# A transformer kernel on one core: the prologue's work in another order, and each batch's lower stack loaded in two pieces ahead of the second parts' stores

### What is the reference?

```python
# layer 0: t is the condition, 8 x 64
h = ada_rmsnorm(x, t, attn_gamma_w, attn_beta_w)          # gamma = t @ gamma_w.T, beta = t @ beta_w.T
q, k, v = split(h @ W_q.T), split(h @ W_k.T), split(h @ W_v.T)   # 16 heads of 16
o = softmax(scale * q @ k.T) @ v
x = x + (t @ attn_alpha_w.T) * (o @ W_o.T)
h = ada_rmsnorm(x, t, ffn_gamma_w, ffn_beta_w)
x = x + (t @ ffn_alpha_w.T) * (silu(h @ gate_w.T) * (h @ hidden_w.T) @ out_w.T + out_b)
# layer 1
u = rmsnorm(x) * (t @ norm_w.T + 1) @ up_w.T
g = act_quant(u_value * gelu(u_gate))                     # 8 bits, per token
x = x + g @ weight_quant(down_w).T                        # ternary weights
```

### What was edited?

In the prologue, the loads of W_o, gate, hidden and out weights are issued right behind x's, each with a semaphore of its own, ahead of the rest of the condition's weights. Nine of the 13 weight groups are transposed and split before the maxima begin (three after x's transposes, five after k's first projection, one after q's second), and four beside the first maxima; they use other PSUM banks. The tables of the remaining conditions move from step 14 to steps 22 to 25, with two copies on ScalarE instead of VectorE. The low parts of the q, k, v weights are spread over the steps, and VectorE makes the second low half of the first normed batch instead of GpSimd. K's first stack (four heads) is issued by ScalarE, behind the fourth q/k piece's copy; SyncE issues q's stack as soon as q's first store has landed. In every later batch, the lower stack comes in two pieces of four heads with a semaphore each, issued before the second parts' stores instead of after them; the fourth shift goes ahead of v's load.

The diff, cut to its core:

```diff
@@ -86,7 +86,12 @@
-    Z_REST, Z_WEIGHTS = 14, 15
+    Z_REST = 22
+    W_TURN = {T_XT1: (0, 3), T_QK[1]: (3, 8), T_QK[2]: (8, 9)}
+    W_HI = {T_HH1: (0, 3), T_QK[1] + 2: (3, 8), T_QK[3] + 1: (8, 9)}
+    W_LO = {T_HH1: (0, 3), T_QK[1] + 2: (3, 8), T_QK[3] + 2: (8, 9)}
+    for n in range(4):
+        W_TURN[T_MAX + n] = W_HI[T_MAX + n] = W_LO[T_MAX + n] = (9 + n, 10 + n)
@@ -213,6 +218,7 @@
         wbank = gen + [pvb]
+        first_bank = [smb[0], pvb, smb[1], stb[0], stb[1], smb[0], pvb, smb[1], stb[0], pvb, gen[1], gen[0], gen[2]]
         up_bank = smb + stb
@@ -330,6 +336,12 @@
+        def stack_part(eng, st, which, parts, b, tile, h0, h1, name):
+            for g, part in enumerate(parts):
+                eng.dma_start(st[g * DH:(g + 1) * DH, tile * HT + h0:tile * HT + h1, :],
+                              parts_d[bass.ds(b, 1), which, part, tile * P + h0 * DH:tile * P + h1 * DH, :].rearrange("o (h d) t -> d (o h) t", d=DH)).then_inc(s[name], 16)
@@ -341,30 +353,34 @@
             sp.dma_start(xa[:, :, :], rows_of(x, 0)).then_inc(s["xa_load"], 16)
+            sp.wait_ge(s["xa_load"], 16)
+            sp.dma_start(raw_o, w["W_o"].rearrange("(r p) i -> p r i", p=P)).then_inc(s["raw_o_load"], 16)
+            for i, n in enumerate(("gate", "hidden")):
+                sp.dma_start(raw_gh[:, KF * i:KF * i + KF, :], w[f"{n}_w"].rearrange("(r p) i -> p r i", p=P)).then_inc(s[f"raw_{n}_load"], 16)
+            sp.dma_start(raw_out, w["out_w"].rearrange("(r p) i -> p r i", p=P)).then_inc(s["raw_out_load"], 16)
             for i, n in enumerate(KINDS[NFIRST:]):
...
             sp.dma_start(obrow[:, :], w["out_b"].rearrange("(o d) -> o d", o=1).broadcast_to([B, D])).then_inc(s["ob_load"], 16)
-            sp.dma_start(raw_o, w["W_o"].rearrange("(r p) i -> p r i", p=P)).then_inc(s["raw_o_load"], 16)
-            for i, n in enumerate(("gate_w", "hidden_w")):
-                sp.dma_start(raw_gh[:, KF * i:KF * i + KF, :], w[n].rearrange("(r p) i -> p r i", p=P)).then_inc(s["raw_ffn_load"], 16)
-            sp.dma_start(raw_out, w["out_w"].rearrange("(r p) i -> p r i", p=P)).then_inc(s["raw_ffn_load"], 16)
...
-                need_sp("st_mm", 2 * STEPS, b - 1, HT * 4 * (tile + 1))
-                pieces = ((0, HT, f"stack{tile}_ld"),)
-                if b == 0 and tile == 0:
-                    sp.wait_ge(s["qkv_t"], len(WG_QKV))
-                    pieces = ((0, GROUP, "stack_first"), (GROUP, HT, "stack0_ld"))
+                pieces = ((0, GROUP, "stack_first"), (GROUP, HT, "stack0_ld")) if tile == 0 else ((0, HT, "stack1_ld"),)
                 for h0, h1, name in pieces:
+                    need_sp("st_mm", 2 * STEPS, b - 1, 4 * (tile * HT + h1))
                     for st, which, parts in ((qst, 0, Q_PARTS), (kst, 1, K_PARTS)):
-                        for g, part in enumerate(parts):
-                            sp.dma_start(st[g * DH:(g + 1) * DH, tile * HT + h0:tile * HT + h1, :],
-                                         parts_d[bass.ds(b, 1), which, part, tile * P + h0 * DH:tile * P + h1 * DH, :].rearrange("o (h d) t -> d (o h) t", d=DH)).then_inc(s[name], 16)
+                        stack_part(sp, st, which, parts, b, tile, h0, h1, name)
+            def first_stack():
+                sp.wait_ge(s["qkv_t"], len(WG_QKV))
+                sp.wait_ge(s["parts0_st"], 16)
+                stack_part(sp, qst, 0, Q_PARTS, 0, 0, 0, GROUP, "stack_first")
+                stack_part(sp, qst, 0, Q_PARTS, 0, 0, GROUP, HT, "stack0_ld")
+                sp.wait_ge(s["parts1_st"], 16)
+                stack_part(sp, kst, 1, K_PARTS, 0, 0, GROUP, HT, "stack0_ld")
@@ -427,28 +443,31 @@
                 if i == -1:
-                    stack(0, 0)
+                    first_stack()
                 if here:
...
                 if prep:
+                    if i != -1:
+                        stack(nxt, 0)
                     store_parts(nxt, 2)
                     store_parts(nxt, 3)
-                    if i != -1:
-                        stack(nxt, 0)
                     need_sp("v_h", TT // 2, nxt, TT // 2)
                     sp.dma_start(v_d[bass.ds(nxt, 1), :, :, :, :].rearrange("o p t h w -> p (o t h w)"), v3[:, :, :, :]).then_inc(s["v_st"], 16)
-                    if i == -1:
-                        sp.wait_ge(s["cw2_t"], 1)
-                        sp.wait_ge(s["wt_t"], 1)
+                if here:
+                    shift(i, 3)
+                if prep and i != -1:
                     v_load(nxt, 0)
+                if i == -1:
+                    stack(0, 1)
+                    sp.wait_ge(s["cw2_t"], 1)
+                    sp.wait_ge(s["wt_t"], 1)
+                    v_load(0, 0)
+                if prep:
+                    shift(nxt, 0)
                 if i == -1:
...
                     sp.dma_start(alpha_d, arow[:, :]).then_inc(s["alpha_stored"], 16)
-                if here:
-                    shift(i, 3)
-                if prep:
-                    shift(nxt, 0)
+                if here and prep:
                     stack(nxt, 1)
@@ -518,7 +537,7 @@
             def h_lo(b, i, h):
-                for k in range(KD):
+                for k in range(1 if (b, i) == (0, 1) else KD):
                     need(pool, f"hh{i}", KD, b, k + 1)
@@ -612,6 +631,12 @@
+            def other_tables():
+                act.wait_ge(s["cw2_t"], 1)
+                act.copy(x1_flat[0:C, 0:(NSC - NFIRST) * D], core_flat[0:C, 2 * S:2 * S + (NSC - NFIRST) * D]).then_inc(s["cw2_tc"], 1)
+                act.copy(cwT_rows, pvb[0:C, :]).then_inc(s["cw2_tc"], 1)
@@ -675,6 +700,9 @@
                             qk_high(b, j)
+                            if b == 0 and j == 3:
+                                act.wait_ge(s["parts1_st"], 16)
+                                stack_part(act, kst, 1, K_PARTS, 0, 0, 0, GROUP, "stack_first")
                     for j, t in enumerate(T_V):
@@ -696,11 +724,13 @@
                         split_hi(WG_QKV, "qkv_t", "qkv_hi", qkv_bank)
-                    if i == -1 and 0 <= z - Z_WEIGHTS < len(WG):
-                        split_hi(WG, "wt_t", "wt_hi", wbank, z - Z_WEIGHTS, z - Z_WEIGHTS + 1)
                     for b in at(z, T_HH1):
...
                         h_hi(b, 1, hp)
+                    if i == -1 and z in W_HI:
+                        split_hi(WG, "wt_t", "wt_hi", first_bank, *W_HI[z])
+                    if i == -1 and z == Z_REST + 1:
+                        other_tables()
                     for b in at(z, T_SQ2):
@@ -769,15 +799,12 @@
-                dve.wait_ge(s["cw2_t"], 1)
-                dve.tensor_copy(x1_flat[0:C, 0:(NSC - NFIRST) * D], core_flat[0:C, 0:(NSC - NFIRST) * D]).then_inc(s["cw2_tc"], 1)
-                dve.tensor_copy(cwT_rows, core_flat[0:C, (NSC - NFIRST) * D:(NSC - NFIRST + 2) * D]).then_inc(s["cw2_tc"], 1)
                 dve.wait_ge(s["tab2_mm"], 1)
...
                 dve.wait_ge(s["row_mm"], 1)
-                dve.tensor_copy(arow[:, 0:2 * D], pvb[0:B, :]).then_inc(s["row_copy"], 1)
+                dve.tensor_copy(arow[:, 0:2 * D], gen[0][0:B, :]).then_inc(s["row_copy"], 1)
                 dve.wait_ge(s["row_copy"], 1)
@@ -936,12 +963,18 @@
                             dve.tensor_copy(cur[:, 0, :].unsqueeze(2), table[:, :, bass.ds(b, 1)]).then_inc(s["cur_set"], 1)
+                        if i == -1:
+                            split_lo(WG_QKV, "qkv_hi", "qkv_lo", qkv_bank, 0, 1)
                         xnorm(b, 1, xa)
                         if i == -1:
-                            split_lo(WG_QKV, "qkv_hi", "qkv_lo", qkv_bank)
+                            split_lo(WG_QKV, "qkv_hi", "qkv_lo", qkv_bank, 1, 2)
                     for b in at(z, T_H1):
...
                         affine(b, 1, 0, 1, 0)
+                        if i == -1:
+                            split_lo(WG_QKV, "qkv_hi", "qkv_lo", qkv_bank, 2, 3)
+                            dve.wait_ge(s["hh1"], KD)
+                            dve.tensor_tensor(hp[1][:, 1, :], h32[:, 1, :], hp[0][:, 1, :].bitcast(F32), ALU.subtract).then_inc(s["hl1"], 1)
                     for c in range(2):
@@ -957,12 +990,12 @@
                             qk_rest(b, j)
-                    if i == -1 and z == Z_REST:
+                    if i == -1 and z in W_LO:
+                        split_lo(WG, "wt_hi", "wt_lo", first_bank, *W_LO[z])
+                    if i == -1 and z == Z_REST + 3:
                         other_tables()
...
                         dve.wait_ge(s["tab2_copy"], 2)
-                    if i == -1 and 0 <= z - Z_WEIGHTS < len(WG):
-                        split_lo(WG, "wt_hi", "wt_lo", wbank, z - Z_WEIGHTS, z - Z_WEIGHTS + 1)
                     if i == B - 1 and z in Z_TERN:
@@ -1077,33 +1110,46 @@
...
+            def other_tables(step):
+                rest_t, rows_t = core_flat[0:C, 2 * S:4 * S], pvb[0:C, :]
+                if step == 0:
+                    pe.wait_ge(s["cond2_load"], 16 * (len(KINDS) - NFIRST))
```

(54 more changed lines are left out.)

### What did one profiled run look like?

The page is one execution under the profiler, slowest core; times in us unless marked ns, Lnnn a source line. Parts: engine busy times, 40 slices in busy tenths (PEclk is TensorE's granted clock), DMA queues, the critical chain, the costliest instruction groups (busy, mean ns, idle before and its releaser), DMA issues.

```text
span 1166.2 us, 19073 instructions
## 1 busy us (share of the span) xinstructions
PE 1057.0 (91%) x6775; PEld 728.6 (62%) x6775; DVE 793.7 (68%) x1617; ACT 556.7 (48%) x1242; POOL 302.8 (26%) x372
## 2 busy tenths in 40 slices
PE   5779689998998999899999989997998999899997
PEld 4424135774675577467556746753776788788775
DVE  2676468668767856876785687667645886567775
ACT  2346356456645645664665556455553322222221
POOL 2302003221321322232132113211222444233331
PEclk9779789999999999999999999999998999999998
DMA  6463452624616261561626145251111111002111
GB/s 216 144 110 75 89 88 88 115 29 104 128 48 107 75 127 20 107 129 54 105 67 135 19 91 119 64 104 58 39 55 50 55 55 42 27 29 73 55 50 37
DMA packets 87965, 92.69 MB, mean 79 GB/s; under 512 B 10448, under 2 KB 85208, under 8 KB 86848
## 3 DMA queue, kind: packets, MB, share of 16 engines
q1 hardware_dynamic: 87056, 90.70, 34.4%
q10 hardware_dynamic: 816, 0.79, 0.2%
HBM read 61.68 MB, written 29.78 MB: 78 GB/s over the span
## 4 chain that ended last, share of the span: by engine, by line
PE 74%; DVE 13%; issue 5%; DMA 3%; POOL 2%; ACT 2%; SPq 1%; POOLq 0%; ACTq 0%; DVEq 0%
PE gen L1054 29%; PE core L1054 13%; PE pvb L1157 10%; PE core L1131 8%; PE core L1145 7%; DVE negmax L818 6%; PE gen L1365 2%; DVE xn L794 1%; PE pvb L1357 1%; PE gen L1112 1%; DMA v_d<-v 1%; ACT xn L617 1%; DMA shift_d<-shift 1%; POOL stat L518 1%; DMA xa<-in_x_dram 1%
## 5 line engine op out<-in xcount | busy, mean ns | idle before, releaser
L818 DVE TENSOR_REDUCE negmax<-core 128x1 f32<-128x512 f32 x512 | 338.2, 685 | 190.6 <-PE core L1131 189.6
L629 ACT ACTIVATE p<-core 128x512 f32<-128x512 f32 x512 | 278.2, 597 | 165.8 <-PE core L1145 163.5
L1131 PE MATMUL core<-kst,qst 96*128 96x512 bf16 x512 | 197.1, 403 | 44.7 <-DVE negmax L818 28.9
L1054 PE MATMUL gen<-hs,wgh 128*128 128x256 f32 x1536 | 219.9, 293 | 8.9 <-DVE a L872 8.9
L1054 PEld LDWEIGHTS gen<-hs,wgh 128*128 128x128 f32 x1536 | 195.6, 189 | 27.6 <-DVE a L872 13.2
L1054 PE MATMUL core<-wup,hp 128*128 128x512 f32 x768 | 193.2, 401 | 0.5 <-POOL hp L581 0.5
L538 POOL TENSOR_TENSOR a<-a 128x256 fp32r<-128x256 f32 x128 | 94.1, 735 | 329.8 <-ACT a L647 329.8
L1145 PE MATMUL core<-qst,kst 99*128 99x512 bf16 x512 | 160.1, 394 | 2.8 <-DMA qst<-shift_d 2.8
L1054 PEld LDWEIGHTS core<-wup,hp 128*128 128x128 f32 x768 | 141.2, 190 | 29.2 <-issue 0.9
L1131 PEld LDWEIGHTS core<-kst,qst 96*128 96x128 bf16 x512 | 46.9, 98 | 166.2 <-DVE negmax L818 79.5
L1157 PE MATMUL pvb<-p,vst 128*32 128x512 f32 x1024 | 129.8, 626 | 0.0
(11 more groups left out here) (151 smaller groups left out, 1181.3 us busy)
## 6 DMA issues: line engine op xcount, KB each, us to landing
parts_d<-qk SPq DMA_DIRECT2D x32, 384.0 KB, 2.6
qst<-parts_d SPq DMA_DIRECT2D x90, 128.0 KB, 4.7
kst<-parts_d SPq DMA_DIRECT2D x90, 128.0 KB, 8.1
v_d<-v SPq DMA_DIRECT2D x8, 1024.0 KB, 11.2
vst<-v_d SPq DMA_DIRECT2D x16, 512.0 KB, 5.7
xa<-in_x_dram SPq DMA_DIRECT2D x8, 512.0 KB, 5.1
xr<-in_x_dram SPq DMA_DIRECT2D x8, 512.0 KB, 3.9
x_d<-x SPq DMA_DIRECT2D x8, 512.0 KB, 6.1
```

The costliest lines, as they stand in the source:

```text
L629: act.activation(p32[:, ring(b, m), k * S:(k + 1) * S], stb[k], ACT.Exp, scale=SCALE).then_inc(s["exp_"], 1)
L818: dve.tensor_reduce(negmax[:, n // TT, n % TT:n % TT + 1], smb[n % 2], AX_X, ALU.max, negate=True).then_inc(s["smax"], 1)
L1054: last = pe.matmul(out_, l, r, start=start and i == 0, stop=stop and i == len(passes) - 1, **kw)
L1131: pe.matmul(smb[n % 2], qst[0:KROWS, h, q * P:(q + 1) * P], kst[0:KROWS, h, :], start=True, stop=True).then_inc(s["smax_mm"], 1)
```

### How long did it take before?

| what | value |
|---|---|
| median of 3 runs | 1160.73 us (1156.8 to 1166.3) |
| the profiled execution's own time | 1168.0 us |
| its span in the profile | 1166.2 us |
| TensorE busy (matmul) | 1057.0 us, 91% |
| VectorE busy | 793.7 us, 68% |
| ScalarE busy | 556.7 us, 48% |
| GpSimd busy | 302.8 us, 26% |
| chain that ended last | TensorE 74%, VectorE 13%, issue 5%, DMA 3% |
| 0 to 45 us: TensorE busy, granted clock | 27.60 us, 0.91 |
| 45 to 68 us: TensorE, VectorE busy | 16.79 us, 21.74 us |
| 113 to 217 us: TensorE busy, granted clock | 86.26 us, 0.87 |
| 217 to 321 us: TensorE busy, granted clock | 97.00 us, 0.98 |

### What did the forecast say?

The prediction took TensorE to wait in three places for things the new order brings sooner: prologue 4, first boundary 9, later boundaries 6, together 19 us off 1160.7, giving 1141 us, range 1125 to 1157.

### Did it help?

Faster: a run takes 1.5% less time than it did.

The kernel took 1146.64 us (median of 4 runs, 1145.94 to 1148.37) against 1161.08 us of the kernel before (4 runs): 14.4 us less by the medians. The ratio over the runs is 0.9852, 95% interval 0.9813 to 0.9891, which stands for 17 us and by the interval for 13 to 22 us. The profiled execution took 1146.07 us, its span is 1144.3 us. The profile of before had a slowish execution (1168.0 us), so the two traces differ by more, 21.9 us, than the medians.

The account below looks back on a forecast made before the run.

Parts of the forecast that it names:

- First batch boundary: At the first batch boundary, 7 us of TensorE idle before maxima and for the shift goes, with about 2 us slow matmuls.
- Later boundaries: At each later batch boundary about 1.2 us of idle ahead of maxima, 8.8 us together, of which 6 us should count.
- The prologue, forecast 4 us: In the prologue, earlier maxima and fewer splits between first maxima and first scores, less a gate-weight delay, save 4 us.
- the maxima may start only some 2 us sooner: In the prologue, k's first-stack issue stands behind the fourth q/k piece on ScalarE, so score maxima gain only some 2 us.
- about five splits leave the stretch, 3 us: Between first maxima and first scores, about five of VectorE's weight-group splits move ahead into idle time, saving 3 us.
- the copies go to ScalarE: In the prologue, the two condition copies go to ScalarE, named beside the splits among the 4 us of gain.
- The feared delay by the gate weights, 1 us: In the prologue, gate weights awaited ahead of the first projection may give 1 us back.
- The strongest counter-case: Gate and hidden loads delay TensorE 8 us once, late v 1 us in seven batches: 1176 us; slower by over 1%, 0.05.

### Why was the prediction right, and where its sizes were off?

The main cause of the measured gain is the order of the transfers at the batch boundaries (the lower stack ahead of the second parts' stores, the fourth shift ahead of v's load): with that order alone, and the old prologue, the kernel took 1151.49 us against 1165.56 on the same chip, 14.1 us less, while the new prologue alone took 1160.53, 5 us less. The forecast was 1141 us, 19 us off, with 1125 to 1157; the kernel took 1146.64, 14.4 off by the medians, and the interval on the ratio (13 to 22 us) holds 19. The two halves, timed by themselves, add up to 19.1 us. Whether the whole brings 14 or 19 stays open within that interval: the kernel before was itself timed at 1156.8 to 1173.2 us.

*First batch boundary, forecast 7 us of idle and 2 of slow matmuls: right.* Putting the new order at the first boundary only, on top of the new prologue, took 9.4 us off (1160.53 to 1151.15). The lower stack, issued ahead of the second stores, is there before its maxima, where 4.55 us of idle stood before; the fourth shift, issued ahead of v's load, no longer waits until v's store has landed, where 2.42 us stood. With the new prologue and the old order the two are 3.98 and 2.32 us, 6.3 of the 9.4. The granted clock accounts for the rest in direction, 0.50 after that idle (the lower level, 1.2 GHz) and 1.00 at the same place without it; how much of it was not measured by itself. What the forecast did not say is which part is needed: with the stack in one piece ahead of the stores the kernel took 1144.83 us, a ratio of 0.9854 to before as against 0.9852 with two pieces. The places in the queue did it, not the cut; the shift's share in this was not tried by itself. The Trainium skill (Perfetto Trace Analysis, section DMA Optimizations) says that splitting a DMA may let some of the work start sooner. This case agrees: with the two pieces behind the stores the maxima had no wait, where one piece there left 3.98 us. But the scores behind them then waited 4.88 us for the shift, and that kernel took 1148.47 us.

*Later boundaries, forecast 6 us from waits of about 1.2 us each: right in size, at 5.7, with one wait misplaced.* The prediction put 8.8 us at the later boundaries; 2.04 of these are batch 1's wait for its upper stack, which the change leaves (1.71 us after). The waits at the six later boundaries summed to 6.7 us in the first trace of before, and the six batches from batch 0's outputs to batch 6's took 623.0 us on average in four traces with the old order there and 617.3 in four without it. Between these groups TensorE's idle time falls by some 7.4 us (42.4 to 35.0) and its busy time, over the same work, rises by 1.8, the latter within the scatter of the traces. By the first two traces alone the gain looked like 3.3 us; the first trace of before had a higher granted clock (1.00 in the 104 us from 321 us on, 0.98 after), and a second trace of before took 2.0 us more over the same batches.

*The prologue, forecast 4 us: 5 measured (2 to 9), and two of its terms were wrong in opposite ways, so that the nearness is luck.* The step "the maxima may start only some 2 us sooner", because k's issue stands behind the fourth q/k piece on ScalarE, failed: they start 5.9 us sooner (43.59 to 37.69). In the kernel before the stack was not what they waited for. Its last first-piece transfer was issued by 36.9 us, but TensorE, in order, first did the condition's tables (33.14 to 40.14) and the first three weight groups (41.01 to 43.79), and went from these to the maxima with no idle between:

```profile
33.00 3.88 SPq L366 DMA_DIRECT2D kst<-parts_d  x6
...
41.88 1.91 PE L1077 MATMUL gen<-ident,p 128*128 128x128 f32 x8
43.59 1.06 PE L1131 MATMUL core<-kst,qst 96*128 96x512 bf16 x2
```

With these out of the way the start falls back to k's stack, whose landing (37.6 us) now ends the wait. The step "about five splits leave the stretch, 3 us" failed the other way. From the first maxima to the first scores it is 22.84 us before and 22.67 after. Eight splits of VectorE did leave, 0.6 us each in the row, 4.8 us, but the tables moved in: VectorE idles 2.44 us while TensorE does them and copies their results for 1.1 us, and its last seven maxima run at 0.70 instead of 0.60 us each, while TensorE is at the lower level of its clock (granted 0.50 from 52.7 to 61 us). After, on VectorE:

```profile
47.78 2.49 DVE L845 TENSOR_REDUCE negmax<-core 128x1 f32<-128x512 f32 x4 [0.46 <-PE core L1173]
52.70 1.29 DVE L845 TENSOR_REDUCE negmax<-core 128x1 f32<-128x512 f32 x2 [2.44 <-PE core L1173]
...
54.09 0.67 DVE L807 COPY al<-gen 8x512 f32<-8x512 f32 x1
54.79 0.41 DVE L810 TENSOR_TENSOR al<-al,xr 8x256 f32<-8x256 f32 x1
...
56.42 4.88 DVE L845 TENSOR_REDUCE negmax<-core 128x1 f32<-128x512 f32 x7
```

That the copies go to ScalarE was counted as a gain, and the tables' arrival in the stretch was not counted at all. The feared delay by the gate weights, 1 us, did not come: the first projection starts at 18.45 us, where it was 19.58, and waits for VectorE's second low half where it waited for GpSimd's; its 12 matmuls take 3.06 us instead of 4.54, after 0.51 us of idle in front of them instead of 3.75.

*The strongest counter-case, 1176 us by queues that turn against the change,* did not come: no wait for gate, hidden weights or v is among TensorE's waits.

### What carries over to other kernels?

Where one in-order queue feeds a stage, look at what stands in front of the transfer that the stage waits for: moving a load ahead of stores that are not needed yet, and a small store ahead of a load that waits, gave all of the boundaries' gain here, cutting the load in two none beyond that. When a transfer is moved forward, count what it pushes back: two pieces behind the stores freed the maxima, and the scores then waited 4.88 us for the shift. And before pricing a prologue by its transfers, ask whether the waiting engine had other work queued in front; here the stack had been issued 6.7 us before TensorE came to it.

### What did the runs show of the hardware that was not expected?

The clock fell behind the same idle in one trace and not in another. Before the transposes of the second norm TensorE waits 1.48 us in each of batches 1 to 5, before and after the change; in batch 2 the eight transposes behind that wait took 1.06 us in the kernel before (granted clock 1.00 from 379.0 to 380.3 us) and 1.94 in the kernel after (0.64 from 354.5 to 357.5 us):

```profile
379.14 1.06 PE L1112 MATMUL gen<-ident,xn 128*128 128x128 f32 x8 [1.48 <-DVE hs L852]
```

```profile
355.53 1.94 PE L1158 MATMUL gen<-ident,xn 128*128 128x128 f32 x8 [1.48 <-DVE hs L879]
```

What decides it was not tried.

The cut changed how long the packets occupy the DMA engines, not how fast the stack moves. The share of queue 1 over the span is 34.4% before, 30.1% after (first fence) and 34.2% with the lower stack in one piece ahead of the stores (second fence), for the same bytes after and there. It is the cut and not the place: with two pieces behind the stores it is 30.1% again.

```profile
q1 hardware_dynamic: 87920, 90.31, 30.1%
```

```profile
q1 hardware_dynamic: 86576, 90.31, 34.2%
```

While transfers of four heads (64 KB) are issued, the DMA engines' share is 0.44 to 0.49 at 134 to 141 GB/s (180 to 188 us after). With eight heads each (128 KB) it is 1.14 and 1.12 at 148 and 146 GB/s (180 to 188 us of the kernel with one piece, where the last of them is issued by 182.8 us and v's store at 183.8). The share adds up the times of packets, so it can pass 1. The store of v, issued behind, landed in a median of 5.5 us after and 4.4 with the two pieces behind the stores, 10.5 with the one piece in front and 11.2 before. It bought no time here: one piece in front took 0.9854 of before's time, two pieces 0.9852.
